# Issuing both key halves of a quad's value products as one burst in a vision-tower attention kernel

## The edit

`values` now takes no key half: it issues both halves, eight matmuls, in one call. The calls move to the step in which the second half stood (2, 6, 10, 14). The waits are the same and stand ahead of the first matmul. Nothing else moves; the last quad of the last image had its two halves together before.

```diff
-            def values(i, quad, c):
-
-                if c == 0:
-                    if quad == 0:
-                        pe.wait_ge(beta_ok, 1)
-                        pe.wait_ge(ones_ok, 1)
-                        pe.wait_ge(v_ok, i + 1)
-                    pe.wait_ge(exp_ok, H * i + 4 * (quad + 1))
-                    if 4 * i + quad >= 1:
-                        pe.wait_ge(oT_ok, 4 * i + quad)
-                for j in range(4):
-                    last = pe.matmul(ps_o[j * 2 * D:(j + 1) * 2 * D, 0:T], vaug[:, i, c, 4 * quad + j],
-                                     prob[:, (4 * quad + j) % 8, c], start=(c == 0), stop=(c == QC - 1))
-                if c == QC - 1:
-                    last.then_inc(pv_ps, 1)
+            def values(i, quad):
+
+                if quad == 0:
+                    pe.wait_ge(beta_ok, 1)
+                    pe.wait_ge(ones_ok, 1)
+                    pe.wait_ge(v_ok, i + 1)
+                pe.wait_ge(exp_ok, H * i + 4 * (quad + 1))
+                if 4 * i + quad >= 1:
+                    pe.wait_ge(oT_ok, 4 * i + quad)
+                for c in range(QC):
+                    for j in range(4):
+                        last = pe.matmul(ps_o[j * 2 * D:(j + 1) * 2 * D, 0:T], vaug[:, i, c, 4 * quad + j],
+                                         prob[:, (4 * quad + j) % 8, c], start=(c == 0), stop=(c == QC - 1))
+                last.then_inc(pv_ps, 1)
...
-                    if h in (1, 2) and t.has(-1):
-                        values(t.img(-1), 3, h - 1)
-                    if h in (5, 6, 9, 10, 13, 14) and t.has(0):
-                        values(t.img(0), (h - 5) // 4, (h - 5) % 4)
+                    if h == 2 and t.has(-1):
+                        values(t.img(-1), 3)
+                    if h in (6, 10, 14) and t.has(0):
+                        values(t.img(0), h // 4 - 1)
...
-            for c in range(QC):
-                values(i, 3, c)
+            values(i, 3)
```

## The computation

```python
k = (x @ Wk).reshape(b, t, h, s).transpose(0, 2, 1, 3)
q = (x @ Wq).reshape(b, t, h, s).transpose(0, 2, 1, 3)
v = (x @ Wk).reshape(b, t, h, s).transpose(0, 2, 1, 3)
dot = jnp.einsum('bhqd,bhkd->bhqk', q * scale, k * scale)
attn = jax.nn.softmax(dot, axis=-1)
out = jnp.einsum('bhqk,bhkd->bhqd', attn, v)
out = out.transpose(0, 2, 1, 3).reshape(b, t, e)
return out @ Wo + bo
```

## Baseline

| | before |
|---|---|
| median of 3 runs | 158.53 us (157.87 to 158.59) |
| profiled execution, its own time | 158.29 us |
| span of its slowest core (core 0) | 156.5 us |
| spans of the other cores | 153.7 to 155.8 us |
| PE busy | 115.5 us, 74% of the span |
| DVE busy | 114.0 us, 73% |
| ACT busy | 66.8 us, 43% |
| share of the chain of waits | PE 55%, DVE 18%, POOL 8%, DMA 6% |
| busiest line of the chain | `ps_o` L1042 (`values`), 11% |

### One profiled run, no edit

How to read it: one execution, slowest core, us unless ns; L and a number is a source line. 1 busy time by engine, 2 the same in 40 slices (tenths; PEclk the granted TensorE clock), 3 DMA queues, 4 the chain that set the end, 5 groups by cost and what they waited for, 6 DMA issues and landing times.

```text
span 156.5 us, 2550 instructions; the slowest of 8 cores (153.7 to 156.5 us)
## 1 busy us (share of the span) xinstructions
PE 115.5 (74%) x852; PEld 77.0 (49%) x852; DVE 114.0 (73%) x298; ACT 66.8 (43%) x142; POOL 49.8 (32%) x67
## 2 busy tenths in 40 slices
PE   0000005749894865989999899999999899999891
PEld 0000004547683633666656456555656365567780
DVE  1678799765599499799575779959995642168893
ACT  3002050001532302376686858657572966732260
POOL 2707929937561505022602600000241026021000
PEclk9999999965998799999999999999999999999998
DMA  4989200500088587571436745106000000000007
GB/s 127 223 267 326 103 0 11 123 0 0 23 227 202 153 207 205 175 211 52 114 112 186 178 130 151 56 29 174 1 4 2 0 4 4 0 0 0 2 7 265
DMA packets 13394, 15.86 MB, mean 101 GB/s; under 512 B 2116, under 2 KB 10436, under 8 KB 13252
## 3 DMA queue, kind: packets, MB, share of 16 engines
q1 hardware_dynamic: 13284, 15.67, 36.0%
q10 hardware_dynamic: 96, 0.02, 0.1%
HBM read 10.34 MB, written 4.19 MB: 93 GB/s over the span
## 4 chain that ended last, share of the span: by engine, by line
PE 55%; DVE 18%; POOL 8%; DMA 6%; issue 5%; ACT 5%; SPq 1%; DVEq 0%; POOLq 0%; ACTq 0%
PE ps_o L1042 11%; PE ps_s L1027 8%; DMA gw<-gate_w 6%; PE ps_m L1014 6%; DVE negm L810 6%; PE ps_a L979 5%; PE ps_b L986 4%; PE ps_m L1138 3%; PE ps_a L972 3%; PE ps_s L1067 3%; PE ps_b L979 3%; DVE res L794 2%; ACT parts L504 2%; POOL prob L425 2%; PE ps_a L1051 2%
## 5 line engine op out<-in xcount | busy, mean ns | idle before, releaser
L810 DVE TENSOR_REDUCE negm<-ps_m 128x2 f32<-128x512 f32 x64 | 41.3, 681 | 13.5 <-PE ps_m L1014 13.2
L575 ACT ACTIVATE prob<-ps_s 128x512 f32<-128x512 f32 x64 | 37.0, 601 | 18.8 <-PE ps_s L1027 18.4
L1014 PE MATMUL ps_m<-ks,qs 96*128 96x256 bf16 x128 | 23.9, 273 | 2.2 <-DVE negm L810 2.1
L1027 PE MATMUL ps_s<-qs,ks 98*128 98x256 bf16 x128 | 24.1, 274 | 1.5 <-ACT prob L575 1.3
L1042 PE MATMUL ps_o<-prob,vaug 128*32 128x256 f32 x256 | 20.2, 390 | 0.3 <-ACT oT L504 0.3
L1067 PE MATMUL ps_s<-w_attn,ident 128*128 128x256 f32 x32 | 11.6, 521 | 9.3 <-DVE img L305 9.3
L447 POOL TENSOR_TENSOR parts<-res,parts 128x512 bf16<-128x512 f32 x7 | 8.4, 1201 | 25.4 <-ACT parts L504 25.4
L1027 PEld LDWEIGHTS ps_s<-qs,ks 98*128 98x128 bf16 x128 | 10.7, 97 | 10.2 <-ACT prob L575 7.6
L1014 PEld LDWEIGHTS ps_m<-ks,qs 96*128 96x128 bf16 x128 | 11.6, 97 | 6.7 <-DVE negm L810 4.5
L1067 PEld LDWEIGHTS ps_s<-w_attn,ident 128*128 128x128 f32 x32 | 8.5, 278 | 10.9 <-issue 9.4
L1063 PE MATMUL ps_o<-gpart,blk 128*128 128x10 f32 x4 | 1.0, 314 | 16.7 <-ACT prob L535 15.4
(11 more groups left out here) (148 smaller groups left out, 209.9 us busy)
## 6 DMA issues: line engine op xcount, KB each, us to landing
parts_scratch<-parts SPq DMA_DIRECT2D x8, 256.0 KB, 2.8
qs<-parts_scratch SPq DMA_DIRECT2D x16, 128.0 KB, 2.7
ks<-parts_scratch SPq DMA_DIRECT2D x16, 128.0 KB, 2.8
gw<-gate_w SPq DMA_DIRECT2D x1, 1152.0 KB, 10.0
img<-x SPq DMA_DIRECT2D x2, 512.0 KB, 8.2
h<-img SPq DMA_DIRECT2D x8, 128.0 KB, 2.8
parts_scratch<-parts SPq DMA_DIRECT2D x8, 128.0 KB, 2.7
ks<-parts_scratch SPq DMA_DIRECT2D x16, 64.0 KB, 2.7
```

What stands on the lines that cost most here:

```text
L575: act.activation(flat(prob[:, h % 8]), ps_s[h % 2][:], ACT.Exp, scale=SCALE).then_inc(exp_ok, 1)
L810: dve.tensor_reduce(negm[:, i % 2, half, c, 2 * j:2 * j + 2], scores, AX.X, ALU.max, negate=True).then_inc(max_ok, 1)
L1014: last = pe.matmul(ps_m[g % 3][:, j * T:(j + 1) * T], qs[i % 2][0:KS, 2 * pair + j, c * P:(c + 1) * P], ks[i % 2][0:KS, 2 * pair + j], sta ...
L1027: last = pe.matmul(ps_s[h % 2][:, c * T:(c + 1) * T], ks[i % 2][0:KM, h, c * P:(c + 1) * P], qs[i % 2][0:KM, h], start=True, stop=True)
```

## Measured

The kernel now needs 1.2% less time.

| | before | after |
|---|---|---|
| median | 158.36 us (157.87 to 158.59, 4 runs) | 156.44 us (156.15 to 156.78, 4 runs) |
| ratio | | 0.9884, 95% interval 0.985 to 0.9918 |
| profiled execution, its own time | 158.29 us | 156.63 us |
| span of the slowest core | 156.5 us (core 0) | 154.8 us (core 7) |
| PE busy | 115.5 us | 112.5 us |

The change makes the kernel 1.2% faster, 1.9 us. These lines of the page after (busy us, mean ns, idle us and releaser) answer to the earlier trace rows; the second is the value product itself, with all 256 records still there.

The account below looks back on a forecast made before the run. The prediction took TensorE to set the pace from 71.8 to 138 us. Its terms, 158.5 - 3.6 + 0.2 + 1.2, gave about 156.3 us; it forecast 156.5 us, range 155.2 to 158.2.

Parts of the forecast that it names:

- TensorE sets the pace of the attention part: From 71.8 to 138 us the chain of waits runs through TensorE almost unbroken, so time taken from its stream shortens the kernel.
- a merged pair saves 0.24 us: For each of 15 quads, putting the second burst directly behind the first saves 0.14 us of filling and 0.10 of changing over.
- the 3.6 of the prediction: Total saving in us claimed for fifteen merged pairs at 0.24 us each.
- VectorE hides one pair: Around 94 to 99 us VectorE is the chain, which hides the saving of one pair, 0.24 us.
- 1.2 us is given back in unfinished exponentials: At twelve places where a burst left a step, TensorE meets unfinished exponentials more often, 0.1 us each, 1.2 us.
- The strongest way to the other side: Uneven TensorE steps starve ScalarE and VectorE; 15 waits of 0.3 us cost 4.5 us, giving 159.4 us; chance of slower 0.08.

## Looking back

### Why the prediction was right, and what it had wrong

**That TensorE sets the pace of the attention part, so that time taken from its stream shortens the kernel: right.** From the first exponential of the first image to the last of all, the time fell from 69.75 to 67.81 us, and that of the kernel from 158.36 to 156.44 us. In two places of the kernel before another engine is the chain: ScalarE with its copies (84.6 to 87.0 us) and VectorE (94.0 to 99.1 us). The prediction named the second alone.

**That a merged pair saves 0.24 us, 0.14 of filling and 0.10 of changing over: right, with 0.22 measured.** This is the main cause of the result. With the two bursts in the same step but a block of scores between them, the kernel took 158.95 us instead of 156.44, and 11 separated pairs cost 2.42 us of the stretch, 0.22 us each, with TensorE's idle time unchanged at 4.0 us. Fifteen pairs make 3.3 us, against the 3.6 of the prediction, and TensorE's busy time in the stretch fell by just that with the change, from 67.1 to 63.8 us. The Trainium skill, in "TensorEngine Tiling (Array Packing)", section "Key Properties", says that going from one tiling mode of the array to another drains TensorE, while different tiles of a mode can work in parallel. The traces fit both: behind products with 32 output rows a full-width block of scores costs 0.32 to 0.34 instead of 0.22 us, while the second eight records of a merged burst cost 0.43 us where the first eight cost 0.57. They show the prices, and not the drain itself.

**That VectorE hides one pair, 0.24 us, around 94 to 99 us: right that its pace is a limit there, its size not isolated.** "Slot" stands here for the time from an image's first exponential to the next image's. The second slot got 0.35 us for four pairs, where adjacency alone is worth 0.73, so 0.38 us went. Of these, 0.22 came back when the last quad's merged burst moved one step earlier, to step 1, and the slot took 17.38 instead of 17.60 us: a wait of 0.45 us for an exponential went, and one of 0.27 us for ScalarE's copy of the bursts' output came back. Moving the second quad's merged burst to step 9 as well removed a 0.6 us wait of TensorE for the copy of the values, and the slot took 17.37 us at best: VectorE, which had been the chain for 5.1 us before the change, was the chain again, for 5.1 us. So the wait of TensorE and the work of VectorE set nearly the same limit, and the rest of the 0.38 us is not split between them.

**That 1.2 us is given back in unfinished exponentials: the step that failed.** The size was right: 3.3 - 1.94 leaves 1.4 us given back in all, against the forecast 0.24 + 1.2, and TensorE's idle time in the stretch grew by that, from 2.6 to 4.0 us. The cause was not: its waits for ScalarE's exponentials were 1.3 us before and 1.4 us after, so at most the 0.2 us just told of the second slot can be put down to them. What came in its place was lost cover. A burst that needs nothing new had stood ahead of a block that does, and gave another engine time to finish for it:

- In step 1 it stood ahead of the transposes of the row maxima, which must wait until VectorE's residual sum has read their bank. Without it TensorE waited 0.35 us in the third slot and 0.55 us in the fourth. With that merged burst put back in step 1, the fourth slot fell from 13.50 to 12.98 us.
- In step 9 it stood ahead of the transposes of VectorE's normalised heads. There TensorE waited 0.40 us in the third slot, and 0.80 us once the wait of step 1 was gone. With the merged bursts of the last and the second quad put in the earlier steps (1 and 9), the third slot fell from 17.45 to 17.02 us.
- In step 9 of the second slot it stood ahead of the same kind of transposes, which there must wait for ScalarE's copy of the values: 0.6 us, of which nothing came back, as said above.

**What the prediction left out works the other way.** In the first slot three pairs gained 1.28 us, where adjacency gives 0.73. The first-half burst of step 13 moved into step 14, where ScalarE's copies are the chain for 2.8 us and TensorE has time to spare. With all merged bursts in the earlier steps, the first slot took 20.90 us instead of 19.22 and the kernel 157.51 us. Of the 1.68 us, 0.58 belong to the burst in step 9, seen with the second and last quads moved, of which only the second has a place in that slot. The rest, 1.1 us, belongs to the one in step 13: the exponential of step 12 starts no later with all bursts moved than with those two (14.97 and 15.02 us after the first), that of step 14 starts 1.15 us later.

The balance against adjacency alone is +0.55 us in the first slot and -0.38, -0.95 and -0.6 in the others (the fourth with 4 x 0.22 = 0.9 us expected). The border between the first two is not sharp, as one wait of TensorE for an exponential, 0.45 us, stands ahead of it before and behind it after. So the median came out at 156.44 where 156.5 was forecast (and 156.3 added up) because a right total stood on one wrong term: 1.9 us of losses in three slots, of another kind than forecast, less 0.55 us that nobody had forecast. That the two came to the forecast 1.4 us is luck. Of the third slot's 0.95 us, 0.48 was recovered by moving bursts; the other half stays open.

**The strongest way to the other side**, one extra wait of half an exponential for each of 15 pairs, 4.5 us in all, did not occur, as the unchanged waits for exponentials show.

### What to carry to other kernels

Where TensorE's stream sets the pace, look for small blocks of another shape that stand alone in it. Here two bursts of 32-row products took 1.00 us side by side and 0.57 each apart. Price the second one from a place where two already touch, and the change of shape from the block behind. Then look at what each moved block stood in front of, because a block with all its inputs ready can cover a wait, and put it ahead of the block that waits for another engine, or under a stretch in which another engine is the chain. The right place can differ from one round of the loop to the next: with the second quad's burst moved from step 10 to step 9, the third slot took 0.43 us less and the first 0.58 more. Where a second engine is close behind, as VectorE in the second slot, removing a wait of 0.6 us gives nothing.

### What the runs showed of the hardware

- Sixteen records of 32 output rows and 256 columns in float32 took 1.00 us of the chain and eight took 0.57, so the first eight carry 0.14 us that the next eight do not.
- In the cases read here the first block behind a burst pays: two matmuls of scores 0.32 to 0.34 instead of 0.22 us, four float32 transposes 0.59 instead of 0.44 us, four projection matmuls 1.06 instead of 0.86 us. The prediction's 0.10 us was read from the scores, the cheapest of these.
- Merging hardly moved the durations of the instructions themselves: the mean record of the burst took 385 ns (390 before) and a row maximum 682 ns (681), while the busy time of the bursts fell from 20.2 to 17.1 us and that of TensorE in the whole kernel from 115.5 to 112.5 us, because more of the records overlap.
